# Causal mask of the transposed scores: from two TensorE matmuls to a GpSimd select with 16 staircase rows

### What does this kernel compute?

```python
x = x + 0.5 * ffn(layernorm(x))
x = x + attn(layernorm(x))
x = x + 0.5 * ffn(layernorm(x))

# attn: 16 heads of 16, 256 positions, 8 batches
scores = einsum("bqhd,bkhd->bhqk", q, k) * scale + alibi_bias
scores = where(causal, scores, -1e9)
p = softmax(scores, axis=-1)
ctx = einsum("bhqk,bkhd->bqhd", p, v)
return ctx @ Wout.T + b_out

# ffn: 256 -> 2048 -> 256, weights in 4-bit codes with a scale for each 32
inter = gelu(xt @ Wg.T) * (xt @ Wu.T)
out = inter @ Wd.T
```

### What does the change do?

- `scores_t` loses its two mask matmuls per pair (`mask` against `identb`, 256 columns each). The block that was closed by them is now closed by the second score matmul.
- The stacked operands `KS` and `QS` get 16 rows more, so the contraction of `scores_t` goes from 102 to 118 rows. In `KS` they hold 1 for the 16 keys of the row's block, in `QS` -30208 for every query ahead of the block: whole blocks of 16 keys that are masked come out very negative. They are built once by GpSimd (`staircase`) and copied in by four DMAs.
- What is left of the mask, inside the blocks, is done after the exponential: a GpSimd select (`p_mask`) sets the masked elements of the two diagonal blocks of each of the two heads, 128 x 512 in all, to 0. ScalarE's `p_high` waits for it.
- GpSimd's `inv_std` for the next feed-forward tile moves from super-step 1 to super-step 2.
- In TensorE's order `scores_t` of the first pair moves ahead of `values`, and that of the second pair right behind `down`.

```diff
@@ sync engine
+            sp.wait_ge(stair_done, 2)
+            for b in range(2):
+                for w, t in enumerate((KS, QS)):
+                    sp.dma_start(t[6 * HD + 6:6 * HD + 6 + STAIR, b].rearrange("r p a s -> r (p a) s"),
+                                 stair[:, w].unsqueeze(1).to_broadcast([STAIR, 2 * PAIRS, S])).then_inc(stair_st, 16)
@@ gpsimd
+            def staircase():
+
+                pool.memset(stair[:, 0], 1.0).then_inc(stair_set, 1)
+                pool.memset(stair[:, 1], 0.0).then_inc(stair_set, 1)
+                pool.wait_ge(stair_set, 2)
+                pool.affine_select(out=stair[:, 1], in_=stair[:, 1], compare_op=ALU.is_ge, fill=-30208.0, base=0,
+                                   pattern=[[1, S]], channel_multiplier=-S // STAIR).then_inc(stair_done, 1)
...
+            def p_mask(c, p):
+
+                k = 8 * c + p
+                part = Pf[:, p % 2, :, 0:2 * P].rearrange("p a (b q) -> p a b q", b=2)
+                pool.wait_ge(exp_done, k + 1)
+                pool.affine_select(out=part, in_=part, compare_op=ALU.is_ge, fill=0.0, base=0,
+                                   pattern=[[0, 2], [0, 2], [1, P]], channel_multiplier=-1).then_inc(p_masked, 1)
...
+                    if u == 2 and odd and f + 1 < 2 * TILES:
+                        inv_std(f + 1)
                     if u == 2 and batch(c + 1):
                         v_third(c + 1)
-                    if u == 1 and odd and f + 1 < 2 * TILES:
-                        inv_std(f + 1)
                     if batch(c):
+                        p_mask(c, 2 * u)
                         p_low(c, 2 * u)
+                        p_mask(c, 2 * u + 1)
                         p_low(c, 2 * u + 1)
@@ scalar, p_high
-                act.wait_ge(exp_done, k + 1)
+                act.wait_ge(p_masked, k + 1)
                 act.activation(Ph[:, p % 2], Pf[:, p % 2], ACT.Copy).then_inc(ph_done, 1)
@@ tensor, scores_t
                 if k > 0:
                     pe.wait_ge(exp_done, k)
+                else:
+                    pe.wait_ge(stair_st, 64)
                 b = c % 2
                 for a in range(2):
-                    r = slice(0, 6 * HD + 6)
+                    r = slice(0, 6 * HD + 6 + STAIR)
                     pe.matmul(ps[:, SCORE + a, 128:384], KS[r, b, p, a, 0:P], QS[r, b, p, a, 0:2 * P], start=True, stop=False,
                               skip_group_check=True)
-                    pe.matmul(ps[:, SCORE + a, 0:128], KS[r, b, p, a, P:2 * P], QS[r, b, p, a, P:2 * P], start=False, stop=False,
-                              skip_group_check=True)
-                for a in range(2):
-                    mm = pe.matmul(ps[:, SCORE + a, 0:256], mask[:, :], identb[:].unsqueeze(1).to_broadcast([P, 2, P]),
-                                   start=False, stop=True, skip_group_check=True)
+                    mm = pe.matmul(ps[:, SCORE + a, 0:128], KS[r, b, p, a, P:2 * P], QS[r, b, p, a, P:2 * P], start=False,
+                                   stop=True, skip_group_check=True)
@@ tensor, the order in a super-step
                     up(f, n0 + 1)
+                    if batch(c):
+                        scores_t(c, 2 * u, maxed)
...
                         values(k, q)
                         values(k, q + 1)
-                    if batch(c):
-                        scores_t(c, 2 * u, maxed)
                     if f > 0 or n0 > 0:
                         down(f, n0 - 1 if f == 0 else n0)
+                    if batch(c):
+                        scores_t(c, 2 * u + 1, maxed)
...
-                    if batch(c):
-                        scores_t(c, 2 * u + 1, maxed)
```

More of the change, by code:

```diff
@@ L34 @@
 CH = 512
+STAIR = 16
 WARM = 12
@@ L119, in macaron_kernel @@
         warm = sb("warm", [1, 1], F32)
+        stair = sb("stair", [STAIR, 2, S], BF16)
         onesb = sb("onesb", [P, P], BF16)
@@ L154, in macaron_kernel @@
         const_init = sem("const_init")
+        stair_set = sem("stair_set")
+        stair_done = sem("stair_done")
+        stair_st = sem("stair_st")
         vx_ones = sem("vx_ones")
@@ L210, in macaron_kernel @@
         exp_done = sem("exp_done")
+        p_masked = sem("p_masked")
         ph_done = sem("ph_done")
@@ L363, in _ @@
             pool.memset(Vx[:, :, :, :, 3 * HD], 1.0).then_inc(vx_ones, 1)
+            def staircase():
[4 more added lines that the diff above has]
+                                   pattern=[[1, S]], channel_multiplier=-S // STAIR).then_inc(stair_done, 1)
+                pool.affine_select(out=stair[:, 0], in_=stair[:, 0], compare_op=ALU.is_ge, fill=0.0, base=0,
+                                   pattern=[[1, S]], channel_multiplier=-S // STAIR).then_inc(stair_set, 1)
+                pool.wait_ge(stair_set, 3)
+                pool.affine_select(out=stair[:, 0], in_=stair[:, 0], compare_op=ALU.is_ge, fill=0.0, base=S // STAIR - 1,
+                                   pattern=[[-1, S]], channel_multiplier=S // STAIR).then_inc(stair_done, 1)
             def inv_std(k):
@@ L416, in _ @@
                             w_low(r)
+                    if u == 1 and c == -2:
+                        staircase()
                     if u == 0 and batch(c + 2):
```

### Where does the old version spend its time?

How to read it: one execution, slowest core, us unless ns; L and a number is a source line. 1 busy time by engine, 2 the same in 40 slices (tenths; PEclk the granted TensorE clock), 3 DMA queues, 4 the chain that set the end, 5 groups by cost and what they waited for, 6 DMA issues and landing times.

```text
span 688.6 us, 13309 instructions
## 1 busy us (share of the span) xinstructions
PE 658.9 (96%) x5040; PEld 434.9 (63%) x5040; DVE 482.6 (70%) x955; ACT 424.9 (62%) x640; POOL 186.5 (27%) x170
## 2 busy tenths in 40 slices
PE   6879899999999999999999999999999999999997
PEld 2445456666667677677677676776666756565654
DVE  7989854578867888877888778887676544454333
ACT  2645533343887877977877887877878743333332
POOL 3545300020243433324423424423334210000000
PEclk9999999999999999999999999999999999999999
DMA  3553000333303302304205106016000000000000
GB/s 103 187 186 109 1 10 1 47 46 48 47 3 48 48 1 49 47 1 65 30 2 75 21 15 79 4 30 91 7 2 3 1 32 1 1 0 31 1 1 31
DMA packets 25320, 25.87 MB, mean 38 GB/s; under 512 B 2602, under 2 KB 23466, under 8 KB 25258
## 3 DMA queue, kind: packets, MB, share of 16 engines
q1 hardware_dynamic: 24578, 24.44, 19.2%
q10 hardware_dynamic: 680, 0.59, 0.3%
HBM read 10.00 MB, written 2.10 MB: 18 GB/s over the span
## 4 chain that ended last, share of the span: by engine, by line
PE 75%; DVE 13%; ACT 5%; issue 4%; DMA 1%; POOL 1%; DVEq 0%; ACTq 0%
PE ps L896 41%; PE ps L959 6%; PE ps L962 6%; PE ps L961 6%; PE ps L1080 3%; DVE ps L703 3%; DVE il L712 2%; ACT ih L466 2%; PE ps L1057 2%; PE ps L1062 2%; DVE yn L673 2%; PE ps L1021 2%; PE ps L1103 2%; PE ps L1002 1%; ACT L458 1%
## 5 line engine op out<-in xcount | busy, mean ns | idle before, releaser
L896 PE MATMUL ps<-yT,WU 128*128 128x512 f16 x762 | 185.4, 379 | 6.8 <-DVE il L712 4.6
L896 PE MATMUL ps<-yT,WG 128*128 128x512 f16 x762 | 185.6, 379 | 0.4 <-DVE yT L622 0.4
L404 POOL TENSOR_TENSOR Pl<-Pf,Ph 128x768 f16<-128x768 f32 x64 | 106.1, 1661 | 217.3 <-ACT Ph L512 217.3
L703 DVE SCALAR_TENSOR_TENSOR ps<-ps,w_down,T 128x512 f32<-128x512 f32 x120 | 90.6, 755 | 84.3 <-PE ps L896 79.5
L458 ACT ACTIVATE T<-ps,w_down 128x512 f32<-128x512 f32 x120 | 82.4, 687 | 91.1 <-PE ps L896 90.3
L959 PE MATMUL ps<-WD,ih 128*128 128x256 f16 x480 | 131.5, 274 | 4.5 <-POOL WD L382 3.5
L962 PE MATMUL ps<-WD,il 128*128 128x256 f16 x480 | 131.4, 274 | 0.0
L961 PE MATMUL ps<-WD,ih 128*128 128x256 f16 x480 | 131.4, 274 | 0.0
L896 PEld LDWEIGHTS ps<-yT,WU 128*128 128x128 f16 x762 | 71.9, 98 | 91.1 <-DVE il L712 7.9
L466 ACT ACTIVATE ih<-ps 128x512 f16<-128x512 f32 x120 | 71.4, 595 | 91.9 <-DVE ps L703 91.6
L712 DVE SCALAR_TENSOR_TENSOR il<-ih,ps 128x512 f16<-128x512 f16 x120 | 82.2, 685 | 61.5 <-ACT ih L466 61.3
(11 more groups left out here) (140 smaller groups left out, 870.2 us busy)
## 6 DMA issues: line engine op xcount, KB each, us to landing
QS<-HL SPq DMA_DIRECT2D x48, 128.0 KB, 4.5
KS<-HL SPq DMA_DIRECT2D x48, 128.0 KB, 4.6
out<-X SPq DMA_DIRECT2D x8, 256.0 KB, 2.6
X<-in_x SPq DMA_DIRECT2D x1, 1536.0 KB, 7.0
wqs<-in_wqkv SPq DMA_DIRECT2D x1, 768.0 KB, 4.3
X<-in_x ACTq DMA_DIRECT2D x2, 256.0 KB, 3.2
pk<-in_gate_pk SPq DMA_DIRECT2D x4, 128.0 KB, 3.1
sc<-in_gate_sc SPq DMA_DIRECT2D x4, 128.0 KB, 2.6
```

Source lines behind the costliest of these rows:

```text
L404: pool.tensor_tensor(Pl[:, p % 2], Pf[:, p % 2], Ph[:, p % 2], ALU.subtract).then_inc(pl_done, 1)
L703: dve.scalar_tensor_tensor(out=up, in0=up, scalar=w_down[:, 1:2], in1=ring((T, Tx), N), op0=ALU.mult, op1=ALU.mult).then_inc(inter_done, 1)
L896: mm = pe.matmul(out, w[:, a, kt, col], b(kt), start=(kt == 0 and j == 0), stop=(kt == KT - 1 and j == 2))
```

### What were the times without the change?

| | us |
|---|---|
| median of 3 runs | 689.76 |
| lowest, highest | 688.65, 691.59 |
| profiled execution, its own time | 690.75 |
| span of its trace | 688.6 |
| TensorE matmuls busy | 658.9 (96%) |
| VectorE busy | 482.6 (70%) |
| ScalarE busy | 424.9 (62%) |
| GpSimd busy | 186.5 (27%) |

### What did the forecast say?

The prediction took TensorE as the limit in the attention stages: 689.8 us, less 14.1 for the mask matmuls, plus 10.4 given back to waits for the select, was put at 686.0 us, range 678.5 to 695.

### Did it help?

Change in run time: +0.29%.

The changed kernel takes 691.86 us (690.98 to 696.28, 20 runs) against 689.88 us before (688.25 to 691.93, 20 runs): a ratio of 1.0029, 95% interval 1.0020 to 1.0039. It is slower by about 2 us, within the half per cent.

What follows compares the result with a forecast made beforehand.

Steps and rivals of the forecast that it cites:

- let the first exponential begin about 0.25 us earlier: ScalarE in the attention super-step read: sooner transposed scores let its first exponential begin near 308.41, about 0.25 us earlier.
- The 14.1 us of the mask matmuls: TensorE in the attention stages: removing two mask matmuls per pair, 0.22 us for each of 64 pairs, frees 14.1 us.
- just behind: In the super-step read, TensorE's next scores began at 311.93, just behind the second exponential, which ended at 311.81.
- priced at 0.87 us and 10.4 us in all: GpSimd select between ScalarE's exponential and rounding: 0.87 us over 512 columns, giving back 10.4 us through TensorE's waits.
- The wait foreseen for it, 0.65 us in 16 super-steps: TensorE's next scores wait about 0.65 us where ScalarE had no idle time: two of four super-steps per batch, 16 in all.
- the two terms: The 14.1 us freed by removing the mask matmuls and the 10.4 us given back to waits for the select.
- The strongest case named for the other side: GpSimd select takes 1.7 us, twice the estimate; 16 super-steps wait 13.6 us more and the kernel ends near 699 us.
- a select at the memset's cost: Cheap case for the GpSimd select, at the cost of a memset (smallest 103 ns): the kernel ends at about 681 us.

### Why was the prediction wrong?

**The main cause.** Moving the transposed scores sooner in TensorE's order costs 5.4 us: with the old order and everything else of the change the kernel takes 686.46 us instead of 691.86, and on the kernel before the order alone adds 5.9 us (695.67 against 689.82). Without that part the change gains 3.4 us. The forecast was 686.0 us, range 678.5 to 695, faster; it came out 2 us slower (ratio 1.0029).

**The step that failed** is the one that counted only a gain for the new order: the sooner transposed scores "let the first exponential begin about 0.25 us earlier". They do: it begins 2.11 us after the GELU in front of it began (309.67 - 307.56) instead of 2.45 (308.66 - 306.21). But nothing was asked about what TensorE waits for at the new places; that cost was put at nothing without a reason. There are two such waits. (A step of the kernel has super-steps 0 to 3, and each of them computes the scores and the transposed scores of two pairs of heads.)
- The first pair's transposed scores overwrite the PSUM bank of the scores just computed, so VectorE's mask and maxima of these must be done. In the super-step that was read they ended 0.12 us ahead of the transposed scores, covered by 0.61 us of value matmuls. Moved ahead of the values, TensorE waits for them: 6.4 us in the attention's stretch (from the first transposed scores to the last value matmul), against 0.1 before. This move alone costs about 2.2 us, by ratios.
- In super-step 0 the second pair's transposed scores stood between the query-key projection and the gate matmuls. They gave ScalarE time for the projection's evictions and its exponential, which TensorE's next scores wait for. Moved ahead of the projection they no longer do, and TensorE waits 0.65 us behind nearly every super-step 0, in every kernel with this move, instead of 0.09 in the kernel before and 0.31 with the select in the old order. The same shows behind super-step 1 with this move alone: 0.80 us instead of 0.53. There ScalarE evicts the transposed maxima ahead of its exponential. The move alone costs about 2.7 us, by ratios.

**The 14.1 us of the mask matmuls** were rightly counted as TensorE's time (64 x 0.22 us). But with them taken out alone, with neither select nor new order, the kernel gains 7.4 us (682.42 against 689.82). Its attention's stretch is 9.2 us shorter; the rest of the 14.1 turns into waits there: 2.6 us more ahead of the scores, 0.6 ahead of the transposed scores, 1.7 at the transposed maxima, which wait for VectorE's remainder of the transposed input, and at the transposes behind them; 14.1 - 2.6 - 0.6 - 1.7 = 9.2. Another 1.8 us are lost outside the stretch (see Open). The prediction saw that TensorE's scores began "just behind" the exponential in one super-step, but charged this edge to the select.

**The select** was priced at 0.87 us and 10.4 us in all. It takes 648 ns and costs 4.0 us (686.46 against 682.42, old order). The wait foreseen for it, 0.65 us in 16 super-steps, was near in sum and not in its places: in the old order TensorE waits 0.60 us in the super-step that was read, but there only in every second step, 0.53 behind super-step 1 and 0.31 behind super-step 0, 9.9 us in all. Of these 1.6 stood in the kernel before and 2.6 come without the select. With the 6.7 us that the matmuls lose by themselves, the select's 4.0 make 10.7 us given back, close to the 10.4 of the sum. So the kernel with the old order took nearly the 686.0 us that was forecast for the new one, and that is luck: the two terms are wrong by amounts that cancel. The strongest case named for the other side, a select of 1.7 us, didn't occur. Two figures of the prediction don't follow from its terms: 689.8 - 14.1 + 10.4 is 686.1, and a select at the memset's cost would leave nearly none of the 10.4 us and end near 676 to 678, not 681.

**What the select costs in the new order is not shown.** With it taken out there the kernel still took 691.92 us. GpSimd's remainder then begins earlier and collides with VectorE's scaling of the context, which goes from 0.29 to 1.73 us, 6 times. TensorE waits 3.7 us less ahead of its scores and 4.0 us more ahead of up matmuls behind the collision, so the two about cancel. With the select in place the scaling is lengthened as well, 12 times of 32, by 2.1 us in all, and no such wait follows. A kernel with neither select nor collision in the new order wasn't tried.

**Open.** Outside the stretch, the time of a kernel less its stretch, the two kernels without staircase rows spend 305.4 and 305.6 us, and the six with them 306.5 to 307.3. Up to the first transposed scores the single profiles show 172.9 and 174.3 us without the rows and 174.7 to 176.4 with them, but profiles that differ by 1.4 us among kernels that are alike up to there don't settle it. A cost of 1 to 2 us of the staircase's set-up is likely and not shown: no kernel had the staircase, or the moved `inv_std`, alone. The other 16 contraction rows cost nothing: from the first to the last of the four matmuls of a pair's transposed scores it is 0.28 us, start to start, with 118 rows as with 102.

### What carries over to other kernels?

Before an instruction is moved sooner in a bound engine's order, list every wait it carries and read when each of them ended in the trace: the work that stood in front of it was its cover. Where the bound engine runs just behind another (here 0.1 us behind the exponential or the maxima), removed work turns into waits: of 14.1 us taken out, 9.2 arrived in the stretch concerned and 7.4 in the kernel. Change the order by itself first; here the order cost 5.9 us by itself and 5.4 with the rest, and hid a gain of 3.4.

### What did the runs show of the hardware?

- GpSimd's select over 128 x 512 fp32 in SBUF takes 648 ns, over 128 x 128 bf16 about 296 ns. By these two rows each further column costs 0.92 ns ((648 - 296) / 384), which leaves 0.18 us of set-up where I had taken 0.1. A tensor_tensor with two inputs over 768 columns takes 1648 ns.
- The VectorE tensor_tensor that scales the context has both inputs in SBUF. Where it begins up to 0.4 us behind the start of GpSimd's tensor_tensor or select, it takes until GpSimd has ended: 1.73 us instead of 0.29, ending 0.15 us behind GpSimd. The trace shows the blocked time as busy time of the VectorE instruction. Where the select begins 0.05 us behind it, the select takes 0.74 us instead of 0.64 and VectorE keeps its 0.29. The Trainium skill, "SBUF — State Buffer", section "Who interferes with whom", says that the two engines share a port pair, an exclusive lock, and that a tensor_tensor with both inputs in SBUF contends with GpSimd's reads; the trace agrees. VectorE's rows with an input in PSUM keep their times: the low part of the down operand is 683 ns with the select and 685 before.
